# Attention: expert rows summed in two parts between other GpSimd work, gathers spread over the batch, split rows in a ring of three

## The diff under test

GpSimd's `add_y` is taken apart. `weigh_y(b, 0)` and `add_x(b)` weight the first set of rows and add x and the bias to it, in its own buffer `yg[0]`, within the batch; `weigh_y(b, 1)` stands at the head of the next batch's body; the two `add_y(b, j)` add the two sets to `part`, one between the splits of products 0 and 1, one behind them. The gathers stand one by one between other work, held back by the counts 8, 11, 14, 15, 20, 23, 26 and 29 (they were 16 to 30 in steps of 2). `y_here` becomes two semaphores. `widen` runs two batches ahead, between the gathers. The split rows get three buffers each, so that `load_x` is issued two batches ahead, behind the first stack load of the batch. x gets a load of its own (`load_rows`), one batch ahead, that waits for GpSimd's addition of x. `store_mask` moves from the head of SyncE's body to its end, ahead of the last top rows.

```diff
-        xh, xl = sb("xh", [P, KD, N], F32R), sb("xl", [P, KD, N], F32R)
+        xh = [sb(f"xh{i}", [P, KD, N], F32R) for i in range(RING)]
+        xl = [sb(f"xl{i}", [P, KD, N], F32R) for i in range(RING)]
...
-            def load_x(b):
-                here, used = val(b), val(2 * b)
+            def load_x(b, c):
+                here, earlier, used = val(b), val(32 * b), val(2 * b - 2 * (RING - 1))
                 if past(b, 1):
+
+                    sp.wait_ge(x_here, earlier)
+                if past(b, RING):
 
                     sp.wait_ge(v_in_psum, used)
...
-                sp.dma_start(x_in[:], one(x_tok[bass.ds(here, 1)])).then_inc(part_here, 16)
-
-            load_x(0)
+
+            def load_rows(b):
+                here, used = val(b), val(6 * b - 4)
+                if past(b, 1):
+
+                    sp.wait_ge(added, used)
+                sp.dma_start(x_in[:], one(x_tok[bass.ds(here, 1)])).then_inc(rows_here, 16)
...
             def body(b, c, first=False, last=False):
                 d = (c + 1) % 3
+                counts = mask_counts(b + 2)
                 top_rows(b, c, 1)
                 if not last:
-                    store_mask(b + 1, d)
                     store_qk(b + 1, d, 0)
                     store_qk(b + 1, d, 1)
                     load_stack(b + 1, d, 0)
+                if not isinstance(b, int) or b + 2 < B:
+                    load_x(b + 2, (c + 2) % 3)
                 top_rows(b, c, 2)
...
                 if not first:
                     store_out(b - 1)
-                    load_part(b)
+                load_part(b)
+                if not last:
+                    load_rows(b + 1)
                 if not isinstance(b, int) or b + 2 < B:
-                    load_x(b + 2)
+                    store_mask(b + 2, (c + 2) % 3, counts)
                 if not last:
                     top_rows(b + 1, d, 0)
...
+            def weigh_y(b, j):
+
+                pool.wait_ge(y_here[j], TB * 16 * (b + 1))
+                pool.sem_inc(begun, 1)
+                nc.gpsimd.tensor_tensor(
+                    yg[j][:], yg[j][:],
+                    keep["weight"][:, j, bass.ds(TB * b, TB)].unsqueeze(2).broadcast_to([P, TB, D]),
+                    ALU.mult).then_inc(added, 1)
+
+            def add_x(b):
+
+                pool.wait_ge(rows_here, 16 * b + 16)
+                for n, term in enumerate((x_in[:], bias[:].unsqueeze(1).broadcast_to([P, TB, D]))):
+                    pool.wait_ge(added, 6 * b + 1 + n)
+                    pool.sem_inc(begun, 1)
+                    nc.gpsimd.tensor_tensor(yg[0][:], yg[0][:], term, ALU.add).then_inc(added, 1)
+
+            def add_y(b, j):
+
+                if j == 1:
+                    pool.wait_ge(part_here, 16 * b + 16)
+                pool.wait_ge(added, 6 * b + (4 if j else 5))
+                pool.sem_inc(begun, 1)
+                nc.gpsimd.tensor_tensor(part[:], part[:], yg[j][:], ALU.add).then_inc(added, 1)
...
             def body(b, c, first=False, last=False):
+                if not first:
+                    weigh_y(b - 1, 1)
                 if not last:
-                    widen(b + 1)
                     split(b + 1, 0)
+                if not first:
+                    add_y(b - 1, 1)
+                if not last:
                     split(b + 1, 1)
                 if not first:
+                    add_y(b - 1, 0)
                     split_on(b - 1, 0)
+                stage_rows(b)
+                gather_y(b, 0, 0, 8)
+                if not first:
                     split_on(b - 1, 1)
-                    add_y(b - 1)
+                gather_y(b, 0, 1, 11)
                 if not last:
                     split(b + 1, 2)
+                gather_y(b, 0, 2, 14)
+                gather_y(b, 0, 3, 15)
+                if not last:
                     split(b + 1, 3)
-                gather_y(b)
+                weigh_y(b, 0)
+                add_x(b)
+                gather_y(b, 1, 0, 20)
+                if not isinstance(b, int) or b + 2 < B:
+                    widen(b + 2)
+                for t in range(1, TB):
+                    gather_y(b, 1, t, 20 + 3 * t)
```

## The program it belongs to

```python
xn = layernorm(x)
qkv = (xn @ qkv_w.T)                       # 16 heads of 16
# blocks of 64 tokens: a query block keeps its best key block and its own
scores = where(tmask, einsum(q, k) * SCALE, -inf)
attn = softmax(scores) @ v @ proj_w.T + proj_b
shared = silu(xn @ Sg) * (xn @ Su) @ Sd
probs = softmax(xn @ Wr); topk_p, topk_i = top_k(probs, 2)   # of 16 experts
routed = sum over the two chosen experts of topk_p * (silu(xn @ Wg) * (xn @ Wu) @ Wd)
out = x + attn + routed + shared
```

## Where the time went without the edit

| | |
|---|---|
| median of 3 runs | 1709.15 us (1704.74 to 1709.72) |
| the profiled execution | 1708.7 us, its span 1706.7 us |
| busy share of the span | TensorE 81%, VectorE 61%, ScalarE 51%, GpSimd 46% |
| chain that ended last | GpSimd additions to `part` 8%, landing of the output store 8%, landing of the top rows 5% |
| DMA | 167 GB/s mean over the span; `load_stack` 6.3 us from issue to landing, `store_qk` 2.6 us (medians) |

### Its profile

The page is one execution under the profiler, slowest core; times in us unless marked ns, Lnnn a source line. Parts: engine busy times, 40 slices in busy tenths (PEclk is TensorE's granted clock), DMA queues, the critical chain, the costliest instruction groups (busy, mean ns, idle before and its releaser), DMA issues.

```text
span 1706.7 us, 28417 instructions
## 1 busy us (share of the span) xinstructions
PE 1383.7 (81%) x8618; PEld 812.8 (48%) x8619; DVE 1035.2 (61%) x1560; ACT 868.0 (51%) x1168; POOL 781.8 (46%) x778
## 2 busy tenths in 40 slices
PE   4988872398888647999898898899898898898984
PEld 3766651388888623443343343344343443443432
DVE  6876552455545408776676676676676776666660
ACT  4444420355555303666565565566565566555662
POOL 2577775022222321365364463463562663652645
PEclk9998985599999857999999999999998999998996
DMA  4666543344444355454554454445435635535411
GB/s 176 236 242 237 207 164 129 124 145 149 158 148 149 125 136 213 148 201 150 176 196 162 174 184 177 175 146 215 173 140 173 221 136 202 186 123 199 175 47 53
DMA packets 119722, 284.59 MB, mean 167 GB/s; under 512 B 16768, under 2 KB 52736, under 8 KB 111424
## 3 DMA queue, kind: packets, MB, share of 16 engines
q1 hardware_dynamic: 101568, 230.75, 38.8%
q0 software_dynamic: 18048, 52.45, 8.8%
HBM read 152.98 MB, written 129.11 MB: 165 GB/s over the span
## 4 chain that ended last, share of the span: by engine, by line
PE 21%; POOL 15%; DMA 14%; SPq 6%; issue 4%; ACT 2%; DVE 2%; POOLq 0%; DVEq 0%; ACTq 0%; another core or an unknown queue 0%
POOL at_part L1349 8%; DMA out<-at_part 8%; PE at_ps_pv L1613 7%; PE at_ring L1599 5%; PE at_ps_work L699 5%; DMA at_stack<-at_top_part 5%; POOL at_yg L1339 4%; PE at_ring L1587 3%; SPq L1168 2%; ACT at_pt L1409 1%; DVE at_top L1449 1%; DMA scratch_stack<-at_qk_part 1%; SPq L1222 1%; POOL at_qk_part L1301 1%; SPq L1201 1%
## 5 line engine op out<-in xcount | busy, mean ns | idle before, releaser
L1449 DVE TENSOR_REDUCE at_top<-at_ring 128x2 f32<-128x1024 f32 x512 | 624.7, 1223 | 321.2 <-PE at_ring L1587 295.1
L1409 ACT ACTIVATE at_pt<-at_ring 128x1024 f32<-128x1024 f32 x512 | 522.8, 1027 | 344.3 <-PE at_ring L1599 313.7
L1599 PE MATMUL at_ring<-at_stack 58*128 58x512 f32 x1024 | 260.8, 507 | 58.4 <-DMA at_stack<-at_top_part 51.3
L1613 PE MATMUL at_ps_pv<-at_pt,at_vx 128*32 128x512 f32 x2048 | 284.0, 628 | 4.4 <-ACT at_pt L1409 4.2
L1587 PE MATMUL at_ring<-at_stack 56*128 56x512 f32 x1024 | 228.7, 443 | 57.0 <-ACT at_pt L1409 25.1
L1599 PEld LDWEIGHTS at_ring<-at_stack 58*128 58x128 f32 x1024 | 98.1, 188 | 292.6 <-issue 196.8
L1331 POOL DMA_INDIRECT at_yg<-scratch_y,at_stage x128 | 123.5, 965 | 208.9 <-ACT at_pt L1409 174.9
L803 POOL DMA_DIRECT2D scratch_y<-ex_y x72 | 52.4, 727 | 223.0 <-ACT ex_y L841 219.0
L1299 POOL CAST at_qk_part<-at_qk_raw 128x512 fp32r<-128x512 f32 x64 | 39.2, 612 | 251.1 <-ACT at_qk_raw L1381 226.3
L284 POOL DMA_INDIRECT scratch_xs<-fr_xn,fr_slot x128 | 126.4, 988 | 56.0 <-issue 35.9
L1587 PEld LDWEIGHTS at_ring<-at_stack 56*128 56x128 f32 x1024 | 102.1, 196 | 96.8 <-ACT at_pt L1409 54.2
(11 more groups left out here) (204 smaller groups left out, 2463.3 us busy)
## 6 DMA issues: line engine op xcount, KB each, us to landing
at_stack<-scratch_stack SPq DMA_DIRECT2D x64, 1024.0 KB, 6.3
scratch_stack<-at_qk_part SPq DMA_DIRECT2D x192, 256.0 KB, 2.6
ex_xg<-scratch_xs SPq DMA_DIRECT2D x144, 128.0 KB, 2.1
scratch_y<-ex_y POOLq DMA_DIRECT2D x72, 256.0 KB, 3.1
fr_x_in<-in_x SPq DMA_DIRECT2D x16, 512.0 KB
scratch_xp<-fr_xh SPq DMA_DIRECT2D x16, 512.0 KB
scratch_xp<-fr_xl SPq DMA_DIRECT2D x16, 512.0 KB
scratch_part<-fr_part SPq DMA_DIRECT2D x16, 512.0 KB
```

What stands on the lines that cost most here:

```text
L1409: nc.scalar.activation(pt[t][:, 2 * pair:2 * pair + 2, :], st_slot(c, j)[:], ACT.Exp, scale=float(HD) ** -0.5).then_inc(exp_ready, 1)
L1449: v.tensor_reduce(cols[:, :, TB * pair + t], slot[0][:], AX, ALU.max).then_inc(s_max, 1)
L1599: last = nc.tensor.matmul(slot[:, half, :], stack[1][r][rows, pl, t * P:(t + 1) * P], stack[0][r][rows, pl, :], start=True, stop=True)
L1613: last = nc.tensor.matmul(ps_pv[2 * HD * g:2 * HD * (g + 1), :], vx[c][:, t, G * q + g, :], pt[t][:, g, :], start=(t == 0), stop=(t == TB ...
```

## Timing with the edit

Run time went down by 6.7%.

| | before | after |
|---|---|---|
| median | 1707.2 us (4 runs, 1704.7 to 1709.7) | 1592.7 us (4 runs, 1587.9 to 1597.7) |
| after / before | | 0.933, 95% interval 0.930 to 0.936 |
| profiled execution (span) | 1708.7 (1706.7) us | 1592.6 (1590.6) us |
| first score product of batch 1 | 713.58 us | 710.04 us |
| batches 1 to 14 | 910.9 us | 812.1 us |

The forecast was 1607 us, its range 1596 to 1632.

The account below looks back on a forecast made before the run. Each batch was held by GpSimd's additions, the output store and late top rows, with TensorE between; 56.9 + 20.2 + 14.4 + 3.0 + 6.7 = 101.2 off 1708.7 gave 1607 us, 80% range 1596 to 1632.

Parts of the forecast that it names:

- Waits for top rows: At the first score product of a batch, TensorE's waits until the top rows land would go: 56.9 us.
- slow starts: Behind long waits TensorE restarts at its lower clock; twelve batch starts would each gain 1.7 us: 20.2 us.
- thirteen such waits make 55.6 us: Step pricing TensorE's waits at the batches' first score products, all as waits for top rows: 55.6 of the 56.9 us.
- TensorE behind VectorE and GpSimd: In mid-batch, VectorE's wait for GpSimd's last addition would go, and TensorE's 1.03 us in each of fourteen batches: 14.4 us.
- The last batch: TensorE's mid-batch wait would go, 3.0 us, and GpSimd's shorter tail of weighting and additions would save 6.7 us.
- Gathers, taken as nothing: The same eight on GpSimd, released by exponentials 8 to 29, each 0.96 us; no term in the sum.
- The ring of three: Split rows loaded two batches ahead take 1 MB from in front of the batch-start top rows; cost nothing, 2 us to spare.
- Rival C: Early split rows delay mid-batch top rows: 1621 us, or slower, 1729; slower 4%, small form within a shared 17%.
- Rivals B: Output store still delays loads and batch-start top rows: 1627 us (17%, shared), or 1673 with the clock falling (6%).
- D: A new wait (x rows, mask, gathers) holds SyncE as long as the old: only 24.1 us come, 1685 us; 4%.

Follow-up runs that it names:

- the run with the sums in one part: Changed kernel with GpSimd's order of before (weighting and four additions ahead of splits 2 and 3, gathers behind), keeping ring, early load and masks: 1680.4 us.
- the first of the two runs: Changed kernel with the four gathers of half 0 let go together behind split 3 (exponential 21), weighting and x addition behind them: 1624.0 us.

## Looking back

### Why the prediction was off, point by point

The sum missed by 14.9 us, but its errors are larger and partly cancel: 13.0 forecast too much at the batch starts and 20.8 left out for the stops; 4.0 in the last batch and 3.5 ahead of batch 1 were left out as well. That it did not miss by more is luck.

*Waits for top rows, 56.9 forecast, and slow starts, 20.2.* Together 64.1 came instead of 77.1. The mechanism held at each step: store, loads and top rows went out within 1.2 us of the forecast times, the long waits are gone, and so is the lower clock behind them. The step that failed is "thirteen such waits make 55.6 us", all counted as waits for the top rows. Two of the starts stand behind the loop's jumps, and one of them, which the earlier trace rows counts, has no releaser in TensorE's timeline of before:

```profile
1105.04 0.80 PE L1599 MATMUL at_ring<-at_stack 58*128 58x512 f32 x2 [4.30 <-issue]
```

There 4.49 and 4.69 us and two slow starts (2.9 us) stayed after the change: 12.1 of the 13.0 missing. Writing out the batches took them away after the change and nothing measurable before it. The Trainium skill (Runtime: NRT & Kernel Launch, Instruction fetch mechanics) says that a taken jump whose target is not at hand stops the engine until it is fetched; these runs agree as to the place and give the price, 9 to 13 us for two jumps; that it is a fetch, none of them shows.

*TensorE behind VectorE and GpSimd, 14.4.* It came to 13.9.

*The last batch, 3.0 + 6.7.* The mid-batch wait went, and the tail's wait fell by 6.97 us. The remaining 3.7 us are in the main the lower clock that followed these two waits and was left out of the sum: the last product of the tail took 2.93 us before and 1.68 after, the two transposes ahead of it 1.09 and 1.12 against 0.63 and 0.65, the product behind the mid-batch wait 2.23 against 1.68. The granted clock of the tail (columns as above; before, then after):

```profile
1690.00:1706.60 16.60, 5.83 (x24) 5.27 (x24) 1.38 (x2) 0.00 (x0) 5.82 (x5) 0.50 0.08 32
1576.50:1590.50 14.00, 4.58 (x24) 4.11 (x24) 1.38 (x2) 0.59 (x1) 4.47 (x5) 0.76 0.09 37
```

*Gathers, taken as nothing.* This is the step that put the time outside the range. "The same eight, let go by exponentials 8 to 29" was costed by GpSimd's own 0.96 us each; that other engines stop beside four of them in a row was in the trace of before (2.5 us as the longest wait of TensorE for an exponential, 0.7 after) and was read as TensorE's own work when I put a batch at 58.5 us. Without the stops it is 57.0. The 20.8 us are no part that adds up, though: spread in the old order the gathers moved the median by 4 us, at the edge of what the runs can tell, since TensorE only came earlier to the wait for the top rows. They count because the top rows came earlier as well, which the range should have held: a stretch that is hidden behind a wait comes to light when the wait goes, in both directions (the stops' 20.8 gained, the jumps' 12 not).

*The ring of three.* The forecast let it carry half of the early top rows ("behind 1 MB instead of 2"). With GpSimd's order changed the early load carries some us; with the old order ring, early load and masks together carry 27. That small rows wait for what stands ahead of them held: in the run with the sums in one part, behind 1 MB, TensorE had them 3.3 to 4.1 us after their issue where it waited for them, against 6.1 to 7.5 behind 2 MB. But it was not needed here: with the loads 6.7 us earlier, the rows come at about TensorE's time even behind 2 MB. Rival C's late rows in mid-batch never showed. Rivals B and D did not come, but D's mechanism is real: with the x addition late, SyncE stood 80.2 us at the x rows, and of the 31 us that the kernel lost 14 are at the batch starts.

*The phases ahead* moved by 3.5 us in unchanged code; between the runs of this study batch 1 began between 705.3 and 716.4 us, which alone blurs a single comparison by some us; without the 3.5 us the time would stand at the lower edge of the range.

### What to carry to other kernels

Before a stretch is called an engine's own work, hold each product there against the same product elsewhere: exponentials that start 2 us behind a finished product are a loss that no list of waits need name. Terms found behind one wait do not add up: ask for each what it becomes once the wait is gone, and put the stops that only the wait hid (a loop's jump) on the other side of the sum. A change of several parts is best taken apart twice, one part alone and all but one; here the spread of gathers gave 4 us alone, and its lack, with the x addition later, cost 20 to 31.

### What the runs showed of the hardware

In the kernel before, four gathers in a row on GpSimd, one every 1.26 us, cost TensorE 1.5 us a batch in the mean, three in a row 0.6 (one run), and the same eight spread nothing in that stretch. It loses them through late starts of ScalarE and VectorE. In eleven of batches 1 to 13 the last late exponential starts 2.0 to 2.5 us after the fourth gather began, with VectorE within 0.2 us of it; TensorE's products that needed neither engine ran on (in batch 2 those of the values, from 822.12 to 823.81). The length of the row is not all: with the batches of that kernel written out four in a row cost 0.7 us a batch, and put back into the changed kernel 0.4 in the first of the two runs.

The Trainium skill (SBUF — State Buffer, Who interferes with whom) says that DMA never contends with a compute engine and that ScalarE waits for no one at the memory's ports; the stops agree with that only if they are not at the ports. Where they are, no run here tells. Open too is why four in a row put back into the changed kernel stopped ScalarE in its looped batches and hardly in the written-out ones, while the kernel before has the stops in both.

A jump back of the loop showed as 2.9 to 4.7 us of TensorE's idle time in the two traces of the changed kernel, with slower products behind it (granted clock 0.60 over 6.1 us behind one); the two jumps together cost 9.3 and 12.6 us by two pairs of medians.
